# 16-head attention: splits read straight from PSUM, paired 64-row score matmuls, and loops written out

**Trace summary.** The page is one execution under the profiler, slowest core; times in us unless marked ns, Lnnn a source line. Parts: engine busy times, 40 slices in busy tenths (PEclk is TensorE's granted clock), DMA queues, the critical chain, the costliest instruction groups (busy, mean ns, idle before and its releaser), DMA issues.

```text
span 1962.5 us, 42453 instructions
## 1 busy us (share of the span) xinstructions
PE 1801.1 (92%) x12739; PEld 1656.6 (84%) x12739; DVE 1591.7 (81%) x4130; ACT 1304.6 (66%) x3178; POOL 869.5 (44%) x1009
## 2 busy tenths in 40 slices
PE   6888979999999999999999989999988989989998
PEld 3657879898999999899999988999877879978997
DVE  5888878999999999999999985555899878995563
ACT  3545557777777787777777775555655646656664
POOL 1445545565555555555555543322333533231111
PEclk7999989999999999999999999999999999999999
DMA  8222200000000000000000001110111111211111
GB/s 278 62 62 79 66 18 8 5 8 8 8 8 5 8 3 8 8 8 8 5 8 3 8 7 31 30 37 25 33 42 36 52 44 33 48 41 44 44 43 43
DMA packets 110877, 64.63 MB, mean 33 GB/s; under 512 B 81530, under 2 KB 92788, under 8 KB 110788
## 3 DMA queue, kind: packets, MB, share of 16 engines
q1 hardware_dynamic: 110788, 63.54, 11.9%
HBM read 59.06 MB, written 4.46 MB: 32 GB/s over the span
## 4 chain that ended last, share of the span: by engine, by line
PE 57%; DVE 20%; issue 12%; ACT 8%; DVEq 1%; POOL 1%; DMA 0%; ACTq 0%; POOLq 0%; SPq 0%
PE bank L257 18%; PE bank L258 17%; PE bank L259 17%; DVE smax L1000 4%; PE bank L1042 3%; ACT prob L1014 2%; DVE xn L338 2%; DVE ptlo L1055 2%; PE bank L375 1%; ACT nf L388 1%; PE bank L434 1%; DVE nTlo L395 1%; DVE hl L573 1%; DVE stats L316 1%; DVE x L637 1%
## 5 line engine op out<-in xcount | busy, mean ns | idle before, releaser
L567 ACT ACTIVATE hf<-bank,vecs 128x512 f32<-128x512 f32 x240 | 167.9, 700 | 311.7 <-PE bank L259 305.7
L573 DVE TENSOR_TENSOR hl<-hf,hh 128x512 fp32r<-128x512 f32 x240 | 199.5, 835 | 157.1 <-ACT hh L567 155.4
L1014 ACT ACTIVATE prob<-bank,nmax 128x256 f32<-128x256 f32 x544 | 253.8, 474 | 92.3 <-DVE nmax L1005 92.2
L330 POOL TENSOR_TENSOR rstd<-vareps,mhalf 128x2 f32<-128x2 f32 x128 | 107.0, 836 | 352.4 <-DVE vareps L326 352.2
L967 POOL TENSOR_TENSOR kklo<-qkf,kkhi 128x256 fp32r<-128x256 f32 x128 | 94.2, 736 | 311.1 <-DVE kkhi L953 311.1
L258 PE MATMUL bank<-WBlo,hh 128*128 128x256 f32 x768 | 218.0, 284 | 0.0
L259 PE MATMUL bank<-WBhi,hh 128*128 128x256 f32 x768 | 217.7, 284 | 0.0
L257 PE MATMUL bank<-WBhi,hl 128*128 128x256 f32 x768 | 217.3, 283 | 0.0
L967 POOL TENSOR_TENSOR qzlo<-qkf,qzhi 64x256 fp32r<-64x256 f32 x256 | 208.3, 814 | 10.0
L257 PE MATMUL bank<-pthi,vlo 128*64 128x256 f32 x512 | 159.7, 312 | 48.1 <-ACT of L1074 30.0
L1031 ACT ACTIVATE prob<-prob,rinv 128x256 f32<-128x256 f32 x272 | 138.7, 510 | 94.7 <-DVE rinv L1024 92.7
(11 more groups left out here) (169 smaller groups left out, 6270.8 us busy)
## 6 DMA issues: line engine op xcount, KB each, us to landing
gates<-gate_scratch SPq DMA_DIRECT2D x96, 256.0 KB, 3.5
agate<-gate_scratch SPq DMA_DIRECT2D x32, 256.0 KB, 3.1
stage<-in_L_cond_W SPq DMA_DIRECT2D x64, 64.0 KB, 2.2
out<-x SPq DMA_DIRECT2D x16, 256.0 KB, 2.2
adaw<-in_L_cond_Wc SPq DMA_DIRECT2D x1, 3072.0 KB, 17.7
stage<-in_L_cond_W_qkv SPq DMA_DIRECT2D x8, 384.0 KB, 3.4
x<-in_x SPq DMA_DIRECT2D x1, 2560.0 KB, 16.9
stage<-in_L_cond_ff_w SPq DMA_DIRECT2D x32, 64.0 KB, 2.1
```

Source lines behind the costliest of these rows:

```text
L567: last = act.activation(dst[:, :], U_BANKS[c % 2][:, :], ACTF[p], bias=vecs[:, at:at + 1])
L573: dve.tensor_tensor(hl[r][:, :], hf[r][:, :], hh[r][:, :].bitcast(F32), ALU.subtract).then_inc(h_lo, 1)
L1014: last = act.activation(dst[:, q, :], src[:, q * SEQ:(q + 1) * SEQ], ACT.Exp, scale=scale, bias=nmax[i][:, q:q + 1], accum_out=rsum[i][:, ...
```

**Timings so far.**

| | us |
|---|---|
| time before, median of 3 | 1963.29 (1960.59 to 1963.7) |
| span of the profiled execution | 1962.5 |
| TensorE busy | 1801.1 (92%) |
| VectorE busy | 1591.7 (81%) |
| ScalarE busy | 1304.6 (66%) |
| GpSimd busy | 869.5 (44%) |
| chain that ended last | TensorE 57%, VectorE 20%, issue 12%, ScalarE 8% |

**Computes.**

```python
qkv = x @ W_qkv                                  # 256 x 3072
q, k, v = jnp.split(qkv, 3, axis=-1)             # 16 heads of 64
attn = jnp.einsum('bqhd,bkhd->bhqk', q, k) * DH ** -0.5
attn = jax.nn.softmax(attn, axis=-1)
out = jnp.einsum('bhqk,bkhd->bqhd', attn, v).reshape(Bq, Tq, INNER)
return out @ W_out + b_out
```

**Patch.**

- q and k of a pair are rounded straight from PSUM by ScalarE (hi), and VectorE subtracts hi from the same PSUM bank (lo); the copies in SBUF and the zero-filled q tile are gone. v goes the same way, into a tile in which 64 zero columns lie between the two heads of a pair.
- The scores of two heads are made together, as 64-row matmuls that alternate between rows 0 to 63 and 64 to 127 of q and k, each head into its own bank.
- The values of both heads of a pair add into one region of 128 rows: 128 stationary columns, of which 64 are zeros, in place of 64 columns. One read takes both heads out, and VectorE forms the lo part.
- The factor 1/8 goes into Wq as it is loaded, and the maximum is negated by its own instruction.
- VectorE keeps the reciprocal of the sum; GpSimd multiplies both halves of the probabilities with it.
- The order of the work in a slot is changed on TensorE, ScalarE and VectorE.
- The loops of the feed-forward phases and of both attentions are written out.

```diff
-        vv = [sb(f"v{k}", [P, TPB, INNER], F32R, att) for k in ("hi", "lo")]
...
+        qk = [[sb(f"qk{k}{i}", [P, 2 * SEQ], F32R, att) for k in ("hi", "lo")] for i in range(2)]
+        VP = 3 * DH
+        vv = [sb(f"v{k}", [P, TPB, PAIRS * VP], F32R, att) for k in ("hi", "lo")]
...
-                dve.memset(spacer[:, 0:1], 0.0)
+                if p == L1_ATTN:
+                    n = min(max(INNER - s * (3 * INNER // SLICES[p]), 0), 3 * INNER // SLICES[p])
+                    if n:
+                        st = views[0][1]
+                        dve.tensor_scalar(st[:, :, 0:n], st[:, :, 0:n], float(DH) ** -0.5, None, ALU.mult
+                                          ).then_inc(q_scaled, 1)
+                        dve.wait_ge(q_scaled, s + 1)
...
+        def v_heads(m, tile, half):
+
+            cols = m[:, tile, half * 4 * VP:(half + 1) * 4 * VP].rearrange("p (j w) -> p j w", w=VP)
+            return [cols[:, :, 0:DH], cols[:, :, 2 * DH:VP]]
...
+                n = PAIRS * own + what[1]
+                if n >= 2:
+                    act.wait_ge(s_mm, 2 * n - 2)
+                act.activation(qk[n % 2][0][:, :], src[:, :], ACT.Copy).then_inc(proj_hi, 1)
...
+                _, half, tile = what
+                if own:
+                    act.wait_ge(pv_mm, HEADS * (own - 1) + 8 * (half + 1))
+                heads4 = src[:, :].rearrange("p (j h d) -> p j h d", h=2, d=DH)
+                for h, dst in enumerate(v_heads(vv[0], tile, half)):
+                    last = act.activation(dst, heads4[:, :, h, :], ACT.Copy)
+                last.then_inc(proj_hi, 1)
...
-                dve.tensor_copy(qz[i][0][0:DH, 0:SEQ], qkf[i][0:DH, 0:SEQ])
-                dve.tensor_copy(qz[i][0][DH:P, SEQ:2 * SEQ], qkf[i][DH:P, 0:SEQ])
-                dve.tensor_copy(kk[i][0][:, :], qkf[i][:, SEQ:2 * SEQ]).then_inc(qk_hi, 1)
+                hi, lo = qk[(PAIRS * own + what[1]) % 2]
+                dve.tensor_tensor(lo[:, :], src[:, :], hi[:, :].bitcast(F32), ALU.subtract).then_inc(proj_lo, 1)
...
-                dve.tensor_copy(v_slice(what)[0], vf[:, :]).then_inc(v_hi, 1)
...
+        def pair_scores(pe, own, j):
+
+            n = PAIRS * own + j
+            hi, lo = qk[n % 2]
+            pe.wait_ge(proj_lo, qk_item(own, j) + 1)
+            if n:
+                pe.wait_ge(exp_ready, 2 * n)
             for q in range(TPB):
-                last = split3(pe, SB_[h % 2][:, q * SEQ:(q + 1) * SEQ],
-                              [m[:, j * SEQ + q * P:j * SEQ + (q + 1) * P] for m in qz[i]],
-                              [m[:, :] for m in kk[i]], True, True)
-            last.then_inc(s_mm, 1)
...
+                for a, b, first in ((lo, hi, True), (hi, lo, False), (hi, hi, False)):
+                    mm = [pe.matmul(SB_[h][:, q * SEQ:(q + 1) * SEQ],
+                                    a[h * DH:(h + 1) * DH, q * P:(q + 1) * P],
+                                    b[h * DH:(h + 1) * DH, SEQ:2 * SEQ],
+                                    start=first, stop=b is hi and not first, skip_group_check=True)
+                          for h in range(2)]
+            mm[0].then_inc(s_mm, 1)
+            mm[1].then_inc(s_mm, 1)
+
+        def score_max(dve, H, src, i):
+
+            dve.wait_ge(s_mm, H + 1)
+            if H >= 2:
+                dve.wait_ge(exp_ready, H - 1)
+            dve.tensor_reduce(nmax[i][:, :], src.rearrange("p (q k) -> p q k", q=TPB), AX_X, ALU.max,
+                              negate=True).then_inc(nmax_ready, 1)
...
+        def prob_inverse(dve, H, i):
+
+            dve.wait_ge(exp_ready, H + 1)
+            if H >= 2:
+                dve.wait_ge(prob_ready, H - 1)
             dve.reciprocal(rinv[i][:, :], rsum[i][:, :]).then_inc(rinv_ready, 1)
-            dve.wait_ge(rinv_ready, n + 1)
-            dve.tensor_scalar(dst[:, 0, :], dst[:, 0, :], rinv[i][:, 0:1], None, ALU.mult).then_inc(prob_ready, 1)
...
+        def prob_weigh(pool, H, i, dst):
+
+            pool.wait_ge(rinv_ready, H + 1)
+            for q in range(TPB):
+                last = pool.tensor_scalar(dst[:, q, :], dst[:, q, :], rinv[i][:, q:q + 1], None, ALU.mult)
+            last.then_inc(prob_ready, 1)
...
-        def head_values(pe, H, h, v_items):
+        def head_values(pe, own, h):
+
+            H = HEADS * own + h
             pe.wait_ge(pt_lo, H + 1)
-            pe.wait_ge(v_lo, v_items)
-            if not early(H, 1):
-                pe.wait_ge(o_ev, H)
+            pe.wait_ge(proj_lo, v_item(own, h // 8) + 1)
+            if H == 0:
+                pe.wait_ge(zeros, 1)
+            if h % 2 == 0 and H:
+                pe.wait_ge(o_lo, H // 2)
+            i, at = h // 2 % 2, h // 2 * VP + h % 2 * DH
             for c in range(TPB):
-                last = split3(pe, OB[0:DH, (h % 2) * SEQ:(h % 2 + 1) * SEQ],
-                              [m[:, c, h * DH:(h + 1) * DH] for m in vv],
-                              [m[:, c * SEQ:(c + 1) * SEQ] for m in pt[h % 2]], c == 0, c == TPB - 1)
+                last = split3(pe, OB[:, i * SEQ:(i + 1) * SEQ], [m[:, c, at:at + P] for m in vv],
+                              [m[:, c * SEQ:(c + 1) * SEQ] for m in pt[h % 2]],
+                              c == 0 and h % 2 == 0, c == TPB - 1 and h % 2 == 1)
             last.then_inc(pv_mm, 1)
...
+        def o_read(act, pair, i):
+
+            act.wait_ge(pv_mm, 2 * pair + 2)
+            if pair >= 2:
+                act.wait_ge(out_mm, pair - 1)
+            act.activation(oT[i][0][:, :], OB[:, i * SEQ:(i + 1) * SEQ], ACT.Copy).then_inc(o_hi, 1)
+
+        def o_rest(dve, pair, i):
+
+            dve.wait_ge(o_hi, pair + 1)
+            dve.tensor_tensor(oT[i][1][:, :], OB[:, i * SEQ:(i + 1) * SEQ], oT[i][0][:, :].bitcast(F32),
+                              ALU.subtract).then_inc(o_lo, 1)
...
             for i, ahead, now, prev, _ in mh_slots(b, first, last):
+                if i % 2 == 0 and ahead:
+                    pair_scores(pe, ahead[0] // HEADS, ahead[1] // 2)
+                prob_transpose(pe, now[0], prob[i % 2], i % 2, 0)
                 if i == LN_SLOT and not last:
...
+                if prev:
+                    head_values(pe, b if i else b - 1, prev[1])
...
             for i, ahead, now, prev, nxt in mh_slots(b, first, last):
-                if nxt:
-                    prob_scale1(act, nxt[0], (i + 1) % 2, prob[(i + 1) % 2], 0)
+                if i % 2 and (i > 1 or not first):
+                    o_read(act, *mh_pair(b, i))
                 mh_projected("scalar", act, b, i, first, last)
+                pt_read(act, now[0], i % 2, 0)
+                if ahead:
+                    score_exp(act, ahead[0], SB_[i % 2], i % 2, prob[i % 2], 1.0)
...
             for i, ahead, now, prev, nxt in mh_slots(b, first, last):
                 if nxt:
-                    prob_scale(dve, nxt[0], (i + 1) % 2, prob[(i + 1) % 2], 0)
+                    prob_inverse(dve, nxt[0], (i + 1) % 2)
+                if ahead:
+                    score_max(dve, ahead[0], SB_[i % 2][:, :], i % 2)
                 if i % 2 and (i > 1 or not first):
-                    o_split(dve, *mh_pair(b, i))
+                    o_rest(dve, *mh_pair(b, i))
+                mh_projected("vector", dve, b, i, first, last)
                 if i == 8 and not last:
                     ln_norm(dve, A, b + 1, 0)
-                if ahead:
-                    score_max(dve, ahead[0], SB_[i % 2][:, :], i % 2, SCALE, 0)
-                mh_projected("vector", dve, b, i, first, last)
+                pt_rest(dve, now[0], i % 2, 0)
...
             for i, ahead, now, prev, nxt in mh_slots(b, first, last):
-                if i % 2 and (i > 1 or not first):
-                    o_rest(pool, *mh_pair(b, i))
-                mh_projected("gpsimd", pool, b, i, first, last)
+                if nxt:
+                    prob_weigh(pool, nxt[0], (i + 1) % 2, prob[(i + 1) % 2])
...
-            with eng.Fori(1, GROUPS // 2 - 1) as pair:
-                for i in range(2):
-                    body(eng, p, 2 * pair + i, i, 2)
+            for g in range(2, GROUPS - 2):
+                body(eng, p, g, g % 2, GROUPS - 1 - g)
...
             body(eng, 0, True, False)
-            with eng.Fori(1, BATCH - 1) as b:
+            for b in range(1, BATCH - 1):
...
```

More of the change, by code:

```diff
@@ L155, in bass_cond_blocks @@
         aT = [sb(f"aT{k}", [P, DC, SEQ], F32R, att) for k in ("hi", "lo")]
[L156 to L159, removed]
-        vv = [sb(f"v{k}", [P, TPB, INNER], F32R, att) for k in ("hi", "lo")]
+        spare = sb("spare", [P, 1024], scope=att)
+        qk = [[sb(f"qk{k}{i}", [P, 2 * SEQ], F32R, att) for k in ("hi", "lo")] for i in range(2)]
+        VP = 3 * DH
+        vv = [sb(f"v{k}", [P, TPB, PAIRS * VP], F32R, att) for k in ("hi", "lo")]
         prob = [sb(f"prob{i}", [P, TPB, SEQ], scope=att) for i in range(2)]
         pt = [[sb(f"pt{k}{i}", [P, 2 * SEQ], F32R, att) for k in ("hi", "lo")] for i in range(2)]
```

(188 more changed lines are left out.)

26 lines of the change are left out of this document (7 added, 19 removed).

**Outcome.** The edit saved 3.2% of the run time.

The changed kernel takes 1900.49 us (median of 4, 1898.0 to 1901.87) against 1963.49 us for the kernel before (4 runs): a ratio of 0.968, 95% interval 0.9667 to 0.9694, 63 us less. The profiled execution has a span of 1897.6 us.

What follows compares the result with a forecast made beforehand. TensorE, with VectorE close behind, was taken to bound the 16-head attention; afterwards TensorE and the chain through both exponentials. 83 us from 128 pairs plus some 10 from loops: 1963 - 93 = 1870 us, range 1815 to 1940.

Steps and rivals of the forecast that it cites:

- The halves save 0.5 to 0.7 us per pair.: In the 16-head attention, a pair's 64-row score matmuls on TensorE, if the array halves run together: 0.5 to 0.7 us saved.
- VectorE falls from 6.4 to about 5.2 us per pair and no longer sets the pace.: In the 16-head attention, VectorE loses weighting, output copy and a small operation: 6.4 to about 5.2 us per pair.
- The written-out loops give 10 us.: Written-out loops drop register waits and branches, some 10 us on top of the attention's saving.
- 6.4 us per pair, 0.65 less, times 128 = 83 us.: 16-head attention: each of 128 head pairs falls from about 7.05 to about 6.4 us, 83 us in all.
- What holds it there is the chain from one pair's scores through both exponentials to the next.: In the attention, next scores wait for both exponentials; this chain of 5.4 to 6.1 us keeps pairs at about 6.4 us.
- the halves do not overlap: Attention scores: no overlap, form switches and 0.2 us more exposed per pair, ending about 1990 us; slower had chance 0.12.

**Why the prediction was right, and which of its terms were off.**

The main cause of the 63 us is that the 64-row score matmuls of a pair's two heads run side by side in the two halves of the array. With both heads taken from the same half, and nothing else changed, the kernel took 1977.8 us against 1900.5: the overlap is worth 77 us, and without it the changed kernel is slower than the kernel before (ratio 1.0075, interval 1.0058 to 1.0092). The written-out loops are the second part: alone in the old kernel they gave 27 us. The changed kernel with its loops kept was not tried.

It pays only together with the rest. The paired scores alone, put into the old kernel with its loops written out, made that kernel 16 us slower (1950.9 against 1935.3 us): VectorE stayed busy for 90 of 100 us, and in 36 of about 57 pairs the scores stood behind the exponentials of the pair ahead. In the changed kernel, with VectorE down to 70 of 100 us and the slots in a new order, TensorE's matmuls waited for 13 of 400 us in all, so time saved on TensorE shortens the run. Whether the work taken off VectorE or the new order was needed more was not separated.

The terms of the forecast of 1870 us, one by one:

- *The halves save 0.5 to 0.7 us per pair.* The mechanism is right, the size too large. Twelve full-height matmuls at 0.12 us took 1.42 us. In the new form the pair's scores take 0.91 us from their start to the transposes, but the step into the scores and the transposes behind them grew as well (0.21 us in place of 0.12, 0.41 in place of 0.35), so that the scores add 1.05 us to TensorE's time: 0.4 us saved, 128 times some 50 us. Without overlap the same count gives 1.76 us, 0.3 more than the old form.
- *VectorE falls from 6.4 to about 5.2 us per pair and no longer sets the pace.* Right, and more so: at 70% of 6.6 us it is about 4.6 us. GpSimd's weighting took 0.93 us for each half of a head, and no matmul of TensorE waited for it between 700 and 1100 us.
- *The written-out loops give 10 us.* Too small: alone they gave 27 us (ratio 0.9868, 0.9847 to 0.9889), 23 of them inside the attention, where about one stop of TensorE per sequence, a little over 1 us long, went away.
- *6.4 us per pair, 0.65 less, times 128 = 83 us.* This is the term that was mis-sized. The attention got shorter by 57 us, from 903 to 846 us, loops included: 6.6 us per pair and 0.44 less. (The 7.05 us per pair before are right, though the stretch ends at 1178 us and not at 1160.)
- *What holds it there is the chain from one pair's scores through both exponentials to the next.* This step failed: in the changed kernel no score waited for an exponential between 300 and 1060 us; that chain showed only where the paired scores stood alone in the old kernel. In its place stands the norm of the next sequence. ScalarE scales it in four operations, 1.9 us in a row, before it goes on to the next read-outs; TensorE idles for 1.85 us in each of 15 sequences, and behind 8 of these stops its granted clock fell from 2.4 to 1.2 GHz (0.75 on average in 831 to 837 us). Taking the norm's result out of the products' path alone gave 8 us, since the next wait, for the output read-out behind the same scalings, took its place. With the scalings left out as well the kernel took 1857.2 us, 43 us less, and between 700 and 800 us TensorE was busy without a gap at full clock. That run leaves work out, so it shows what this block costs where it stands, not what another order would give. An estimate from the rows of the changed kernel comes to the same: 15 stops of 2.1 us (2.45 us between starts where 0.35 is usual) and 8 sequences that are 1.5 us longer for the clock make 43 us. Without the scalings the attention took 802 us, 6.3 us per pair, so the 6.4 us forecast lay close to TensorE's own work at full clock.

That the measured 1900 us lay only 30 us above the forecast owes something to luck: the loops gave 17 us more than was put down for them, against a saving of the halves that was too large and a stop of 43 us that was not foreseen.

The strongest way to the other side, "the halves do not overlap", was the right one to name: with both heads taken from one half the kernel came out slower, at 1978 us against 1990 us said.

The parts do not add. The whole change without the overlap took 1977.8 us, the old kernel with its loops written out 1935.3: the rest of the change, without the overlap, costs 42 us, of which the 0.3 us per pair that the 64-row form costs without overlap are an estimated 40. And the paired scores without the rest cost 16 us.

**What to carry to other kernels.**

Before a saving on one engine is counted, find what paces it: the same paired matmuls cost 16 us in the old order with VectorE busy for 90 of 100 us, and their overlap gave 77 us where TensorE hardly waited. When an engine takes over the pace, look for the one place per turn where it still stops, and follow it to the in-order engine behind it; removing only the wait that shows may uncover the next one behind the same block of work. Count the longer steps around a change of form too, not only the matmuls themselves: they took 0.3 of the 0.7 us that twelve matmuls side by side could have saved here. Write loops out as a run of its own, so that its gain is not credited to the rest.

**What the runs showed of the hardware.**

Matmuls of the two halves did not keep to the program's order among one another: with six of head 0 issued ahead of six of head 1, the first three of head 1 ran beside the last three of head 0, and the twelve took nine steps, 1.25 us, where they took 0.91 us alternating and 1.62 us from one half. That edit, which only reorders the matmuls, therefore took away about half of the overlap: 35 of 77 us.

Loops written out moved more instruction data (1.70 MB against 0.74 MB on one of the two instruction queues), and the kernel was 27 us faster. The Trainium skill, "Runtime: NRT & Kernel Launch", Instruction fetch mechanics, says that a taken branch can break the prefetch of instructions and stall the engine; the direction agrees with the 27 us, but no run here shows that such stalls were the cause.

A stop of 1.85 us was followed by a lower granted clock in 8 of 15 sequences of the changed kernel: the products that had started every 0.12 us then started every 0.21 us, soon after TensorE had resumed. Behind the other 7 the clock stayed full, and with both heads taken from one half it fell behind 1 of 15 such stops. So the stop alone doesn't decide it, and what does is open.
